# Attention on one core: where the first half of a key tile's values stands in TensorE's order

### Which function is being tuned?

```python
q = (x @ wq).reshape(b, s, H, HD)
k = (x @ wk).reshape(b, s, H, HD)
v = (x @ wv).reshape(b, s, H, HD)
cos, sin = _rope_cos_sin(s, HD)
q = _apply_rotary(q, cos, sin)
k = _apply_rotary(k, cos, sin)
scale = 1.0 / jnp.sqrt(jnp.float32(HD))
scores = jnp.einsum('bqhd,bkhd->bhqk', q, k) * scale
causal = jnp.tril(jnp.ones((s, s), dtype=bool))
scores = jnp.where(causal[None, None], scores, jnp.finfo(scores.dtype).min)
probs = jax.nn.softmax(scores, axis=-1)
out = jnp.einsum('bhqk,bkhd->bqhd', probs, v).reshape(b, s, d)
```

### What does the change do?

In the list `main`, the first half of key tile j-1's values, which stood behind the last score of the second head (h = 1) of key tile j, now stands behind the last score of the last head (h = GH - 1), directly ahead of the second half's values. The planner then weaves the ring units in anew; nothing else differs.

```diff
@@ -1156,9 +1156,9 @@
                 a, z = queries(j, half)
                 main.append((("score", n), ((z - a) + P * (a == j * P)) * columns))
                 if j >= 1 and half == 1:
-                    if h == 1 and j - 1 < QT // 2:
-                        main.append((("value", j - 1, 0), 4 * (D - (j - 1) * P) * columns))
                     if h == GH - 1:
+                        if j - 1 < QT // 2:
+                            main.append((("value", j - 1, 0), 4 * (D - (j - 1) * P) * columns))
                         a, z = queries(j - 1, 1)
                         main.append((("value", j - 1, 1), 4 * (z - a) * columns))
             main.append((("value", QT - 1, 1), 4 * P * columns))
```

### Where does the old version spend its time?

One profiled execution on the slowest core, in us unless ns is written; L12 is line 12 of the kernel. 1 busy time (PEld: TensorE's weight loads), 2 busy tenths in 40 slices (PEclk: granted clock), 3 DMA queues, 4 the chain that ended last, 5 costly groups with the idle time before them and its releaser, 6 DMA issues. The chain is left out here.

```text
span 1048.8 us, 19063 instructions
## 1 busy us (share of the span) xinstructions
PE 1016.9 (97%) x6350; PEld 635.7 (61%) x6350; DVE 763.5 (73%) x2284; ACT 564.6 (54%) x1185; POOL 280.5 (27%) x509
## 2 busy tenths in 40 slices
PE   5999999999999999899999999999999999989998
PEld 4888778887888886533434444444344444338886
DVE  4777657676766667998888889888888988313564
ACT  3545454443323332265767776776777777763332
POOL 2564795443346664540000000000000000000131
PEclk9999999999999999988999999999999999999999
DMA  9601000001003375474324444422344440000012
GB/s 269 221 2 41 41 1 1 1 2 41 1 1 91 91 134 138 101 151 62 106 39 63 62 62 62 57 44 40 49 62 63 61 62 3 2 2 0 1 70 91
DMA packets 46605, 62.61 MB, mean 60 GB/s; under 512 B 12201, under 2 KB 24873, under 8 KB 46001
## 3 DMA queue, kind: packets, MB, share of 16 engines
q1 hardware_dynamic: 44736, 60.79, 27.8%
q10 hardware_dynamic: 1776, 0.66, 0.3%
HBM read 42.16 MB, written 18.87 MB: 58 GB/s over the span
## 5 line engine op out<-in xcount | busy, mean ns | idle before, releaser
L1485 ACT ACTIVATE att_probs<-bank 128x512 f32<-128x512 f32 (+3 forms) x768 | 326.9, 497 | 129.7 <-PE bank L1366 118.9
L1625 DVE CUSTOM_DVE_ANT_0 bank<-bank,att_behind 128x128 f32<-128x128 f32 (+3 forms) x512 | 247.1, 501 | 25.6 <-PE bank L1332 24.6
L1362 PE MATMUL bank<-att_q_rows,att_k_rows 99*128 99x512 bf16 (+3 forms) x768 | 225.8, 332 | 4.6
L1332 PE MATMUL bank<-att_k_rows,att_q_rows 96*128 96x512 bf16 (+3 forms) x768 | 224.5, 334 | 4.7 <-DVE att_part_max L1625 3.3
L1629 DVE TENSOR_REDUCE att_part_max<-bank 128x1 f32<-128x512 f32 x256 | 175.9, 687 | 10.8 <-PE bank L1332 9.2
L1380 PE MATMUL bank<-att_probs,att_v_rows 128*32 128x512 f32 (+3 forms) x1536 | 160.6, 497 | 0.0
L1332 PEld LDWEIGHTS bank<-att_k_rows,att_q_rows 96*128 96x128 bf16 x768 | 65.7, 98 | 153.9 <-DVE att_part_max L1625 77.0
L1362 PEld LDWEIGHTS bank<-att_q_rows,att_k_rows 99*128 99x128 bf16 x768 | 73.7, 98 | 74.1 <-ACT att_probs L1485 44.8
L295 PE MATMUL bank<-w_hi,ffn_xt_lo 128*128 128x512 f32 x256 | 109.8, 429 | 2.1 <-DVE x L529 0.9
L1366 PE MATMUL bank<-att_ident_b,att_causal 128*128 128x128 bf16 x512 | 108.2, 221 | 0.0
L1539 POOL COPY att_v_rows<-v_then_o 128x512 f32<-128x512 f32 x16 | 9.8, 611 | 348.1 <-PE bank L1380 348.0
(11 more groups left out here) (162 smaller groups left out, 1763.5 us busy)
## 6 DMA issues: line engine op xcount, KB each, us to landing
att_q_rows<-q_parts SPq DMA_DIRECT2D x96, 128.0 KB, 4.3
att_k_rows<-k_parts SPq DMA_DIRECT2D x96, 128.0 KB, 7.1
q_parts<-att_parts SPq DMA_DIRECT2D x48, 128.0 KB, 2.4
k_parts<-att_parts SPq DMA_DIRECT2D x48, 128.0 KB, 2.4
x<-in_L_attn_data SPq DMA_DIRECT2D x4, 1024.0 KB, 12.5
out<-x SPq DMA_DIRECT2D x16, 256.0 KB, 2.0
raw<-in_L_ffn_W_base SPq DMA_DIRECT2D x1, 1024.0 KB, 7.5
raw_mask<-in_L_attn_mask SPq DMA_DIRECT2D x1, 1024.0 KB, 8.0
```

The costliest lines, as they stand in the source:

```text
L1332: nc.tensor.matmul(bank[:, 0:w], q_rows[buf][0:ROWS, h, i * P:(i + 1) * P], k_rows[buf][0:ROWS, h, half * D:half * D + w], start=True, sto ...
L1362: last = nc.tensor.matmul(bank[:, 0:z - a], k_rows[buf][0:ROWS + 3, h, j * P:(j + 1) * P], q_rows[buf][0:ROWS + 3, h, a:z], start=True, st ...
L1485: nc.scalar.activation(probs[j % 2][:, h, a:z], scores[n % NBANK][:, 0:z - a], ACT.Exp, scale=float(HD) ** -0.5).then_inc(exped, 1)
L1625: nc.vector.tensor_tensor_reduce(out=bank[:, 0:w], in0=bank[:, 0:w], in1=behind[:, D - w:D], scale=1.0, scalar=NEG, op0=ALU.add, op1=ALU.m ...
```

### What were the times without the change?

| | |
|---|---|
| time, median of 3 | 1050.8 us |
| the profiled execution, its own time | 1050.71 us |
| its span in the profile | 1048.8 us |
| TensorE matmul busy | 1016.9 us (97%) |
| VectorE busy | 763.5 us (73%) |
| ScalarE busy | 564.6 us (54%) |
| value matmuls (line 1380), busy | 160.6 us, 1536 records |
| score matmuls (line 1362) and mask (line 1366), busy | 225.8 us and 108.2 us |
| maximum matmuls (line 1332), busy | 224.5 us |

### What did the forecast say?

The prediction took TensorE's issue order to set the pace in the attention stretch. Saving 4.6 us from touching value pairs, less 1.8 us returned as waits, gave -2.8 us: 1048.0 us, between 1041.5 and 1055.

### What happened to the run time?

Run time went up by 0.98%.

The change made the kernel slower: 1060.74 us (median of four, 1058.56 to 1061.93) against 1050.76 us (1049.04 to 1051.5) in the same session, a ratio of 1.0098 with a 95% interval of 1.0084 to 1.0113. That is 10.0 us. The profiled execution took 1061.93 us, its span 1060.0 us, 11.2 us more than the span before.

The account below looks back on a forecast made before the run.

Parts of the forecast that it names:

- TensorE's issue order sets the pace and the other two have slack: Attention stretch: TensorE 39.80 us of matmul in 40 us, VectorE 35.52, ScalarE 27.37; the others' slack called little.
- a lone value block pays about 0.24 us for entry and exit: Value blocks on TensorE: a lone one costs about 0.24 us beyond its columns; two touching share one entry and exit.
- 1.2 pairs a group would touch: Joined value halves, some touching only at j = 3 and 4: 1.2 x 16 x 0.24 us, 4.6 us saved.
- the longer pause would return about 0.1 us a group to TensorE as waits: At j = 1 and 2, one pause up to 2 us replacing two of 1 us costs 1.8 us in all.
- what three banks hold: Score banks feeding ScalarE: three hold at most 3 x 0.6 us of exponentials, set against the longer pause.
- The way to the other side: Key tiles 1 and 2: starved ScalarE delays scores 0.3 us each, 9.6 us against 4.6 saved: 1055.8 us; slower 0.28.

### Why was the prediction wrong?

The prediction said 1048.0 us, between 1041.5 and 1055, and gave faster 0.48. The measured 1060.74 us lies above that range, and the kernel became slower than the 1050.76 us before instead of faster.

The main cause: in the stretch of key tiles 1 to 3 TensorE's scores are paced by ScalarE through three score banks, and the value blocks were the work that TensorE did in the meantime. Once both halves stand behind the last score, the scores of a key tile follow each other with only maxima between them; TensorE waits for exponentials during ScalarE's burst of eight, and ScalarE then waits for TensorE during the joined values. ScalarE's pauses from key tile 1 to the start of key tile 4 of one group grew from 4.68 to 6.30 us, and the plain group from 30.23 to 30.71 us. Added up from TensorE's starts, the time beyond the columns grew by 0.69 us ahead of scores, by nothing ahead of VectorE's maxima, and shrank by 0.24 us at the entries and exits of value blocks. Two pairs of runs show that ScalarE carries it. With every exponential halved (from the first group's third key tile on), the new order took 30.07 us a group and the old 30.06 us, and the whole kernels 1046.02 and 1043.70 us: 10.0 us of difference became 2.3. With every maximum halved instead, the new order stayed at 30.71 us a group against 30.05 us in the old, and the kernels took 1054.99 and 1042.19 us. And one sign that needs no experiment: an extra copy that ScalarE does in a few groups was free before and costs 0.41 us a group after, ahead of the scores of the very key tile in which it stands.

Point by point:

- "TensorE's issue order sets the pace and the other two have slack": half right, and the root of the miss. TensorE busy for 39.80 of 40 us counts matmuls whose ends overlap short waits. In key tile 3 of the changed kernel a score with 0.21 us of columns is followed by the next start only after 0.53 us, and its own row counts 0.39 us of that as busy. ScalarE's slack, 27.37 us busy in 40, is an average over the group; it lies in the late key tiles with short exponentials and in the pauses, not in the bursts.
- That a lone value block pays about 0.24 us for entry and exit, saved when two touch: right. Apart, the 128-column and 512-column halves of key tile 3 took 0.36 and 1.00 us to the next matmul; touching, the two took 1.22 us together, 0.14 us less, and one late entry of 0.10 us is saved too. The trace after:

```profile
731.11 0.22 PE L1332 MATMUL bank<-att_k_rows,att_q_rows 96*128 96x128 bf16 x1
731.26 1.28 PE L1380 MATMUL bank<-att_probs,att_v_rows 128*32 128x128 f32 x16
732.48 0.66 PE L1332 MATMUL bank<-att_k_rows,att_q_rows 96*128 96x256 bf16 x3
```

  The Trainium skill, TensorEngine Tiling, section Key Properties, states that a change of tiling mode drains TensorE. The values run in the 128x32 mode and their neighbours on 128 columns, and the trace agrees with such a cost at each change, 0.24 us for entry and exit.
- That 1.2 pairs a group would touch, 19.2 in all, for 4.6 us: right in number. In the first 14 groups one pair touches, the two halves of key tile 3, and three, two and one maxima stand between the halves of key tiles 0, 1 and 2; in the last two groups, with few maxima left to weave, two and four pairs touch. That is 20 pairs, 4.8 us. That the sum comes so close is partly luck: the prediction had some pairs touching behind the scores of key tiles 3 and 4 in every group alike; in the first 14 groups all touch behind those of key tile 4 and none behind those of key tile 3, and the last two groups make up for it.
- That the longer pause would return about 0.1 us a group to TensorE as waits, 1.8 us in all (0.1 us in 16 groups is 1.6): this is the step that failed. A plain group lost 0.48 us net of the 0.24 us saved, so the waits are 0.72 us, seven times the estimate. With the extra copy it is 0.41 us more, and the first two groups together lost 2.66 us net. The prediction compared ScalarE's pause, which it sized rightly at up to 2 us (2.25, 1.99 and 2.06 us measured), with what three banks hold and stopped there; it did not ask what TensorE would do, with the filler gone, in the burst behind the pause.
- The way to the other side that the prediction named, ScalarE holding back the scores behind the double block by 0.3 us for each of key tiles 1 and 2, 9.6 us, is what happened in kind. It deserved the larger chance. Its size came out differently: 0.15 us in each of key tiles 1 and 2, and 0.37 us in key tile 3, which the prediction left out. From the first score of key tile 3 to that of key tile 4 TensorE took 4.78 us after and 4.19 us before; 0.22 us of that is one maximum more woven in there. So its 1055.8 us (with 4.6 us of saving taken off) is nearer than the forecast but 4.9 us short.

VectorE has little slack either. With the values joined but the maxima left in their old places the kernel took 1062.69 us, and there a plain group has 1.81 us ahead of maxima where the kernel before and the changed one have 0.54 us, and 1.46 us ahead of scores. So weaving the maxima in anew did not cause the loss: it removed 1.27 us a group of waiting for VectorE, at the price of 0.34 us more ahead of scores and of most of the touching pairs, and got back about 2 us in all. Moving only the 128-column half, which is 0.36 us long, changed nothing (ratio 0.9999, interval 0.9989 to 1.0010).

What stays open: about 0.25 us a group of waits that are left in the new order with halved exponentials, where they just use up the saving; the 2.3 us between the medians of those two kernels, which their profiled executions do not show (1046.22 us in the old order, 1045.6 us in the new) and which is within what executions of one of them differ by; why the first two groups lose more than the others; and which of the three longer halves costs how much when it is moved alone, which was not tried.

### What carries over to other kernels?

In an in-order engine that feeds two others through a few banks, the pieces of work that need no such bank are filler: spread them over the stretch in which a consumer sets the pace. When such pieces are gathered in one place, look less at the consumer's pause than at the burst behind it, in which the feeding engine has nothing else to do: with halved exponentials the longest pause was 2.75 us, longer than with full ones, and the group was as short as in the old order. Read the pace of a stretch from the steps between starts and from the brackets of the weight loads, not from TensorE's busy share, and look for a group that carries a little extra work on the suspected engine: if the extra is free, the engine has slack there, and if it is not, the engine sets the pace.

### What did the runs show of the hardware?

- A matmul block in the 128x32 arrangement between bf16 matmuls on 128 columns started 0.10 us late and held TensorE about 0.15 us longer than its columns: `value` of 512 columns took 1.00 us to the next start for 0.85 us of columns. Two such blocks in a row pay it once.
- The Trainium skill, TensorE: Matmul & The Clock Gate, section Step-by-step, says that matmuls stay in program order and only weight loads are pulled ahead. The traces agree: at 725.80 us the score waits for its bank, released by an exponential after 0.44 us, and no later matmul passes it.
- The schedule repeats to the hundredth: the plain groups of the kernel before differ by 0.01 us, those of the changed kernel too, and those of no run by more than 0.06 us, so 0.48 us of 30 is read without doubt from a single trace.
